# Second-layer attentions of a two-layer decoder: score pairs as one stream across calls, maxima scheduled further ahead, three context buffers, and PSUM split 4 + 2 + 2

## What was changed

One stream of score pairs over all calls: a call's last value sums are issued beside the next call's first scores, and yT leaves ScalarE's list between two pairs. The value sums alternate between banks 6 and 7, which takes one bank from the side units (three become two). Own calls now do 12 units and con calls 52 of the call after next (0 and 36 before; 8 in sa, 0 before). Side units may stand at every place of a call; the projection of the last batch is spread over the places of a batch's first call. The preparation in xa moves by some calls, the context's queries and keys have three buffers, the loads are reordered, and the projection's turned y lies in the normed x.

```diff
@@ -51,7 +51,7 @@
 SW = 4 * SH
 
 
-LEAD = 36
+LEAD_SELF, LEAD_OWN, LEAD_CON = 8, 12, 52
 
 
 E, F = 8, 1024
@@ -1401,21 +1401,24 @@
     def cleared(self, pe):
         pe.wait_ge(self.s_const, self.buffers + 2)
 
+    def buffer(self, b, g):
+        return (b * NG + g) % self.buffers
+
     def load(self, sp, b, g):
-        u = g % self.buffers
+        u = self.buffer(b, g)
         Split.load_queries(sp, self.dq, b, g, self.q[u], self.loaded[u])
         Split.load_keys(sp, self.dk, b, g, self.k[u], self.loaded[u])
 
     def loads_until(self, b, g):
-        return (b * (NG // self.buffers) + g // self.buffers + 1) * Split.LOADS * 16
+        return ((b * NG + g) // self.buffers + 1) * Split.LOADS * 16
 
 
 class Call:
 
 
     def __init__(self, n, b, kind, g, pair0):
-        self.n, self.b, self.kind, self.g, self.u, self.pair0 = n, b, kind, g, g % kind.buffers, pair0
-        self.beside = [[] for _ in range(2 * (kind.U + 2))]
+        self.n, self.b, self.kind, self.g, self.u, self.pair0 = n, b, kind, g, kind.buffer(b, g), pair0
+        self.beside = [[] for _ in range(2 * kind.U)]
 
 
 class Plan:
@@ -1424,7 +1427,7 @@
 
 
 
-    GAP = 4
+    GAP, OUT = 4, 8
 
     def __init__(self, kinds, lead, prep_head, prep_at):
 
@@ -1455,27 +1458,30 @@
                 end = max(end, at["max", c.n + 2, 0] + lead(c))
             own, count, done = stream[done:end], end - done, end
             extra = list(prep_at.get(c.n, ()))
-            b, at_b = divmod(c.n, self.per)
-            if b and at_b == 0:
-                extra = [("y", b - 1, 0)] + [("py", b - 1, h) for h in range(KD)] \
-                    + [("px", b - 1, a) for a in range(TT // 2)] + extra
             for i, unit in enumerate(extra):
                 own.insert((i + 1) * count // (len(extra) + 1) + i, unit)
-            places, first = len(c.beside), 4
-            last = places - 4
             if c.n:
-                c.beside[first].append(("out", c.n - 1, 0))
+                c.beside[self.OUT].append(("out", c.n - 1, 0))
             for i, unit in enumerate(own):
-                c.beside[first + i * (last - first) // len(own)].append(unit)
-        self.tail = [("out", self.NC - 1, 0), ("y", B - 1, 0)] + [("py", B - 1, h) for h in range(KD)] \
-            + [("px", B - 1, a) for a in range(TT // 2)]
+                c.beside[i * len(c.beside) // len(own)].append(unit)
+            if c.b and c.n % self.per == 0:
+                late = self.project_of(c.b - 1)
+                for i, unit in enumerate(late):
+                    c.beside[self.OUT + 1 + i * (len(c.beside) - self.OUT - 1) // len(late)].append(unit)
+        self.tail = [("out", self.NC - 1, 0)] + self.project_of(B - 1)
         order = self.head + [u for c in self.calls for place in c.beside for u in place] + self.tail
+        self.pairs = [(c, s) for c in self.calls for s in range(c.kind.U)]
         self.index = {}
         for unit in order:
             if unit[0] in ("max", "turn", "out", "prep", "py", "px"):
                 self.index[unit] = len(self.index)
 
 
+    @staticmethod
+    def project_of(b):
+        return [("y", b, 0)] + [("py", b, h) for h in range(KD)] + [("px", b, a) for a in range(TT // 2)]
+
+
 class Attention:
 
 
@@ -1488,7 +1494,7 @@
 
 
 
-    PAIRS, SIDES, PROBS = 2, 3, 4
+    PAIRS, SIDES, PROBS = 2, 2, 4
     SCALE = HD ** -0.5
     LINKS = 4
 
@@ -1607,14 +1613,14 @@
     def pe_values(self, pe, c, kt):
         _, kn = c.kind.tiles[kt]
         lo, hi = self.span(c, kt)
-        if kt == 0 and c.n:
-            pe.wait_ge(self.s_yT, c.n)
+        if kt == 0 and c.n > 1:
+            pe.wait_ge(self.s_yT, c.n - 1)
         if kt == 0 and c.g == 0:
             self.freed(pe, self.prep.last_value(c))
         pair = c.pair0 + 2 * kt
         pe.wait_ge(self.weighed, pair + 2)
         for h in range(4):
-            mm = pe.matmul(self.bank[h * SH:h * SH + HD + 1, 7, lo:hi], c.kind.V[c.b % 2][0:kn, kt, 4 * c.g + h, :],
+            mm = pe.matmul(self.bank[h * SH:h * SH + HD + 1, 6 + c.n % 2, lo:hi], c.kind.V[c.b % 2][0:kn, kt, 4 * c.g + h, :],
                            self.pr[0:kn, (pair + h // 2) % self.PROBS, h % 2, 0:hi - lo], start=kt == 0,
                            stop=kt == len(c.kind.tiles) - 1, skip_group_check=True)
         mm.then_inc(self.summed, 1)
@@ -1624,14 +1630,17 @@
             self.pe_unit(pe, unit)
         cleared(pe)
         pe.wait_ge(self.s_clean, 1)
-        for c in self.calls:
-            for s in range(c.kind.U + 2):
-                if s < c.kind.U:
-                    self.pe_scores(pe, c, s)
+        pairs = self.plan.pairs
+        for p in range(len(pairs) + 2):
+            if p < len(pairs):
+                c, s = pairs[p]
+                self.pe_scores(pe, c, s)
                 for unit in c.beside[2 * s]:
                     self.pe_unit(pe, unit)
-                if s % 2 and s >= 3:
-                    self.pe_values(pe, c, (s - 3) // 2)
+            if p % 2 and p >= 3:
+                before, sb = pairs[p - 3]
+                self.pe_values(pe, before, sb // 2)
+            if p < len(pairs):
                 for unit in c.beside[2 * s + 1]:
                     self.pe_unit(pe, unit)
         for unit in self.plan.tail:
@@ -1691,7 +1700,7 @@
                                     src[:, :, :, 0:HD], bc(self.rec[:].unsqueeze(3), [P, TT, 4, HD]), ALU.mult), unit)
 
     def dve_run(self, dve):
-        dve.memset(self.bank[:, 7, :], 0.0).then_inc(self.s_clean, 1)
+        dve.memset(self.bank[:, 6:8, :], 0.0).then_inc(self.s_clean, 1)
         for unit in self.plan.head:
             self.dve_unit(dve, unit)
         for c in self.calls:
@@ -1712,6 +1721,8 @@
             self.free(act.activation(c.kind.q[c.u][Heads.ROWS:Heads.FULL, step, :],
                                      self.side_bank(self.plan.index[unit])[Heads.ROWS:Heads.FULL], ACT.Copy), unit)
         elif what == "py":
+            if step == 0:
+                self.filled(act, ("prep", min(i + self.project.ahead, B - 1), self.prep.TURN - 1))
             self.filled(act, unit)
             self.free(act.activation(self.project.yT[:, step, :], self.side_bank(self.plan.index[unit]), ACT.Copy),
                       unit)
@@ -1730,19 +1741,29 @@
         act.activation(self.pr[0:kn, pair % self.PROBS, :, 0:hi - lo], self.bank[0:kn, r:r + 2, 0:hi - lo],
                        ACT.Exp, scale=self.SCALE).then_inc(self.weighed, 1)
 
+    def act_yT(self, act, c):
+        act.wait_ge(self.summed, (c.pair0 + c.kind.U) // 2)
+        if c.n:
+            self.filled(act, ("out", c.n - 1, 0))
+        act.activation(self.yT[:], self.bank[:, 6 + c.n % 2, :], ACT.Copy).then_inc(self.s_yT, 1)
+
     def act_run(self, act):
         for unit in self.plan.head:
             self.act_unit(act, unit)
-        for c in self.calls:
-            for s in range(c.kind.U + 2):
-                if s < c.kind.U:
-                    self.act_exp(act, c, s)
-                for unit in c.beside[2 * s] + c.beside[2 * s + 1]:
+        pairs = self.plan.pairs
+        for p in range(len(pairs) + 2):
+            if p < len(pairs):
+                c, s = pairs[p]
+                self.act_exp(act, c, s)
+                for unit in c.beside[2 * s]:
                     self.act_unit(act, unit)
-            act.wait_ge(self.summed, (c.pair0 + c.kind.U) // 2)
-            if c.n:
-                self.filled(act, ("out", c.n - 1, 0))
-            act.activation(self.yT[:], self.bank[:, 7, :], ACT.Copy).then_inc(self.s_yT, 1)
+            if p % 2 and p >= 3:
+                before, sb = pairs[p - 3]
+                if sb == before.kind.U - 2:
+                    self.act_yT(act, before)
+            if p < len(pairs):
+                for unit in c.beside[2 * s + 1]:
+                    self.act_unit(act, unit)
         for unit in self.plan.tail:
             self.act_unit(act, unit)
 
@@ -1760,10 +1781,11 @@
 class Project:
 
 
-    def __init__(self, nc, k, sb, sem, name):
-
-        self.k = k
-        self.w, self.bias, self.yT = sb(f"{name}_w", [P, KD, D]), sb(f"{name}_b", [P, D]), sb(f"{name}_yT", [P, KD, T])
+    def __init__(self, nc, k, sb, sem, name, ln, ahead):
+
+        self.k, self.ahead = k, ahead
+        self.w, self.bias = sb(f"{name}_w", [P, KD, D]), sb(f"{name}_b", [P, D])
+        self.yT = ln.xn[:].rearrange("p t n -> p (t n)").rearrange("p (h t) -> p h t", h=KD)
         self.s_w, self.s_b = sem(f"{name}_w"), sem(f"{name}_b")
 
     def load(self, sp, w, bias):
@@ -1859,6 +1881,8 @@
         elif kind == "scale":
             if n:
                 at.filled(dve, ("prep", n - 1, self.TURN - 1))
+            if n > at.project.ahead:
+                at.filled(dve, ("px", n - 1 - at.project.ahead, TT // 2 - 1))
             self.ln.scale(dve, n, n)
         elif kind == "sums":
             dve.wait_ge(self.s_pool, n * self.POOL + 1)
@@ -1962,8 +1986,8 @@
             prep_at[4 * b - 6] = [("sums", b, 0)]
```

(35 more changed lines are left out.)

## The program it belongs to

```python
def _L1_attn_ref(x, Wqkv, bqkv, Wproj, bproj, qn_w, kn_w):      # "sa"
    qkv = x @ Wqkv.T + bqkv
    q, k, v = ...                                  # q and k rms-normed per head
    attn = jax.nn.softmax(jnp.einsum('bhsd,bhtd->bhst', q, k) * scale, axis=-1)
    out = jnp.einsum('bhst,bhtd->bhsd', attn, v)
    return out.transpose(0, 2, 1, 3).reshape(B, S, D) @ Wproj.T + bproj

def _L1_xattn_ref(x, cross_input, ...):                         # "xa"
    att = jnp.where(causal, jnp.einsum('bhqd,bhkd->bhqk', q, k) * scale, -jnp.inf)
    y = jnp.einsum('bhqk,bhkd->bhqd', jax.nn.softmax(att, axis=-1), v)      # "own"
    attc = jnp.einsum('bhqd,bhkd->bhqk', qc, kc) * scale                    # 1601 context keys
    y = y + jnp.einsum('bhqk,bhkd->bhqd', jax.nn.softmax(attc, axis=-1), vc) # "con"
    return y.transpose(0, 2, 1, 3).reshape(x.shape[0], T, C) @ Wp + bp
...
    x = x + _L1_attn_ref(_layernorm(x, axis=-1), ...)
    x = x + _L1_xattn_ref(_layernorm(x, axis=-1), ctx_512, ...)
```

## Where the time went without the edit

| what | before |
|---|---|
| median of three runs | 3459.59 us |
| profiled execution: its own time / its span | 3472.35 us / 3470.6 us |
| TensorE busy over the span | 2854.9 us (82%) |
| VectorE busy | 1894.3 us (55%) |
| ScalarE busy | 1230.9 us (35%) |
| mean granted clock of TensorE | 0.895 |
| stretch 2300 to 2400 us (xa): TensorE / VectorE / ScalarE busy, granted clock | 94.61 / 63.25 / 58.34 us, 0.95 |
| stretch 2400 to 2500 us (xa): the same | 86.76 / 70.00 / 46.81 us, 0.90 |

### Profiler output for the unedited kernel

How to read it: one execution, slowest core, us unless ns; L and a number is a source line. 1 busy time by engine, 2 the same in 40 slices (tenths; PEclk the granted TensorE clock), 3 DMA queues, 4 the chain that set the end, 5 groups by cost and what they waited for, 6 DMA issues and landing times. The chain is left out here.

```text
span 3470.6 us, 40642 instructions
## 1 busy us (share of the span) xinstructions
PE 2854.9 (82%) x15166; PEld 1596.9 (46%) x15166; DVE 1894.3 (55%) x3652; ACT 1230.9 (35%) x1832; POOL 486.8 (14%) x267
## 2 busy tenths in 40 slices
PE   4888887887789749996478785999899889988868
PEld 3555555555565538885223323333333333333236
DVE  5677667776322421112466653666656656666475
ACT  1223222322121102221044561454555555655620
POOL 3000000000000042221532306212021120200000
PEclk8999999999899959998679997798999999899989
DMA  1000000000000246663221203232221312221000
GB/s 42 10 16 17 14 11 17 17 14 3 27 10 9 69 160 182 182 182 95 67 73 55 64 19 104 76 84 65 48 66 45 77 43 60 65 48 29 1 26 25
DMA packets 124193, 192.49 MB, mean 55 GB/s; under 512 B 15624, under 2 KB 102928, under 8 KB 118160
## 3 DMA queue, kind: packets, MB, share of 16 engines
q1 hardware_dynamic: 115888, 180.29, 18.6%
q0 software_dynamic: 8160, 10.26, 1.7%
HBM read 134.98 MB, written 55.53 MB: 55 GB/s over the span
## 5 line engine op out<-in xcount | busy, mean ns | idle before, releaser
L1648 DVE TENSOR_REDUCE xa_at_part<-xa_bank 128x1 f32<-128x400 f32 (+5 forms) x1280 | 637.4, 550 | 238.3 <-PE xa_bank L1580 171.9
L1730 ACT ACTIVATE xa_at_pr<-xa_bank 128x1024 f32<-128x1024 f32 (+4 forms) x544 | 497.1, 947 | 390.7 <-PE xa_bank L1603 243.1
L1580 PE MATMUL xa_bank<-xa_con_k,xa_con_q 96*128 96x400 bf16 (+1 forms) x1024 | 333.1, 364 | 57.5 <-DVE xa_at_part L1648 12.6
L1598 PE MATMUL xa_bank<-xa_con_q,xa_con_k 99*128 99x512 bf16 (+1 forms) x832 | 256.6, 395 | 9.2 <-ACT xa_at_pr L1730 8.3
L1580 PEld LDWEIGHTS xa_bank<-xa_con_k,xa_con_q 96*128 96x128 bf16 x1024 | 98.3, 99 | 341.7 <-DVE xa_at_part L1648 158.3
L1617 PE MATMUL xa_bank<-xa_at_pr,xa_con_V 128*17 128x512 f32 (+1 forms) x1664 | 220.6, 598 | 0.6 <-ACT xa_at_pr L1730 0.6
L1316 ACT ACTIVATE ex_hT<-ex_bank,ex_b 128x256 f32<-128x256 f32 x184 | 87.1, 473 | 295.6 <-PE ex_bank L1166 295.5
L1648 DVE TENSOR_REDUCE sa_at_part<-sa_bank 128x1 f32<-128x512 f32 x256 | 160.5, 681 | 15.0 <-PE sa_bank L1580 14.6
L1166 PE MATMUL ex_bank<-ex_xsT,ex_W 128*128 128x256 f32 x736 | 165.5, 384 | 0.9 <-DVE ex_xsT L1260 0.9
L1178 PE MATMUL ex_bank<-ex_W,ex_hT 128*128 128x256 f32 x736 | 162.7, 379 | 0.0
L1730 ACT ACTIVATE sa_at_pr<-sa_bank 128x1024 f32<-128x1024 f32 x128 | 127.0, 1024 | 76.0 <-PE sa_bank L1598 75.8
(11 more groups left out here) (406 smaller groups left out, 4936.2 us busy)
## 6 DMA issues: line engine op xcount, KB each, us to landing
ex_W<-in_ex_w SPq DMA_DIRECT2D x46, 1024.0 KB, 7.1
con_k_parts<-xa_parts SPq DMA_DIRECT2D x24, 400.2 KB
xa_con_k<-con_k_parts SPq DMA_DIRECT2D x16, 600.4 KB, 8.1
ga_w<-in_ga_w SPq DMA_DIRECT2D x16, 448.0 KB
xa_con_k<-con_k_parts SPq DMA_DIRECT2D x16, 400.2 KB, 10.0
sa_q_parts<-sa_parts SPq DMA_DIRECT2D x48, 128.0 KB
sa_sa_q<-sa_q_parts SPq DMA_DIRECT2D x16, 384.0 KB, 3.9
own_q_parts<-xa_parts SPq DMA_DIRECT2D x48, 128.0 KB
```

What stands on the lines that cost most here:

```text
L1580: mm = pe.matmul(dst[:, 0:N], c.kind.q[c.u][0:Heads.ROWS, h, t * P:(t + 1) * P], c.kind.k[c.u][0:Heads.ROWS, h, at:at + N], start=True, st ...
L1598: mm = pe.matmul(self.bank[0:kn, 2 * (pair % self.PAIRS) + a, 0:hi - lo], c.kind.k[c.u][0:Heads.FULL, 2 * pp + a, at:at + kn], c.kind.q[c. ...
L1648: self.free(dve.reduce_max(self.part[i % 2][:, t, h, chunk:chunk + 1], self.side_bank(self.plan.index[unit])[:, 0:N], axis=AX), unit)
L1730: act.activation(self.pr[0:kn, pair % self.PROBS, :, 0:hi - lo], self.bank[0:kn, r:r + 2, 0:hi - lo], ACT.Exp, scale=self.SCALE).then_inc( ...
```

## Timing with the edit

Run time went up by 3.5%.

| | before | after |
|---|---|---|
| median | 3460.77 us (same chip as after) | 3582.09 us (3578.79 to 3583.33) |
| ratio to before, 95% interval | 1 | 1.0348 [1.033, 1.0366] |
| span of the profiled execution | 3470.6 us | 3577.1 us |
| VectorE / TensorE busy | 1894.3 / 2854.9 us | 1979.1 / 2878.6 us |
| mean granted clock | 0.895 | 0.906 |

A forecast was written before the change was run, and what follows sets the result against it. Both attentions were taken as bound by the order in which TensorE, VectorE and ScalarE hand banks to each other; gains of 56 + 82 + 15 less 24 made 129 us, so 3330 us, range 3250 to 3425 us.

The forecast's parts named there:

- I take 0.5 us a call, 24 us: Side banks, three to two: TensorE waits sooner for a turn's bank held by ScalarE; a cost of 24 us.
- strongest rival: Two side banks: each of 1536 maxima waits 0.12 us more, 184 us, giving 3515 us; chance of slower 0.11.
- The drain at each call's end goes: Call ends: value sums, yT and first exponentials no longer stand in line; 1.7 us for each of 48 calls, 82 us.
- the projection was spread over a call: Projection: spreading it over places gains some 15 us.
- 12 maxima move into the con call: xa: own call loses 5.9 us, con call gains 2.4 us; 3.5 us a pair, 56 us in 16.

## Looking back

### Why the prediction was wrong

A gain of 129 us was forecast (3330 us, faster), and the kernel became 121 us slower. The main cause is the third side bank, given away to the value sums. A side bank is a PSUM bank through which TensorE hands short results on; most of them are maxima, each one matmul of TensorE and one reduction of VectorE. A call is the attention of four heads: an own call over the 512 own keys, a con call over the 1601 keys of the context. sa and xa are the two attentions that were changed. With two side banks instead of three and nothing else changed, the kernel before went from 3460 to 3681.66 us; with three given back to the changed kernel, at one bank of value sums, it took 3385.45 us, against 3582.01 us with two and one. By itself the bank is worth 197 us in the changed kernel, at the same granted clock (0.908 and 0.910), and 222 us in the kernel before, where the granted clock in xa also fell, from 0.92 to 0.85.

**The step that failed: "I take 0.5 us a call, 24 us" for the lost bank.** It was priced by the turns alone (maxima turned into rows of the queries, which ScalarE copies out). The banks' main load is the 1536 maxima, and each holds its bank for 1.01 us in a con call: 0.38 us from its matmul to its reduction, 0.56 us of reduction, 0.07 us back to TensorE. With two banks TensorE can't go past a maximum until the one two units back is reduced, and since it works in order, the scores and value sums behind it wait too. 31 such waits, 12.4 us, stood in a con call of 45.3 us; with three banks there were 14, 4.5 us, and the call took 38.9 us (waits of 0.85 us that stand behind value sums are left out of both). With reductions over half of the columns, two banks left as they were, the kernel took 3467.12 us: the length of the reductions is on the path, though that run doesn't tell holding a bank from VectorE's own pace. The prediction named just this as its strongest rival, 0.12 us more for each maximum; measured are 196.6 / 1536 = 0.13 us over both attentions, and 0.12 us in a con and an own call without preparation (62.6 us with two banks, 53.3 us with three, 80 maxima). The mechanism was seen, and its price came out right, though the prediction shows no working for it. The error was to give it the small chance: VectorE waited 238.3 us for TensorE in front of its reductions before the change, and that was read as room. But VectorE can stand idle for want of a filled bank: with two banks it did so for 0.69 us in each round of five maxima, with three for 0.25 us.

The Trainium skill, "PSUM — Partial Sum Buffer", section "PSUM bank collisions raise a hardware error", says that two engines may not touch the same bank on the same partitions at once, not even at other columns of it. No run here tried it. The kernel holds a bank through the whole reduction in any case, since the next maximum writes the same columns.

**"The drain at each call's end goes": about right in the sum, its parts not told apart.** A call's value sums, ScalarE's copy of them (yT) and the next call's first exponentials should no longer stand in line, and the projection was spread over a call; this was priced at 82 + 15 = 97 us. With three side banks, one bank of value sums and the maxima shared out as before (36 and 44 to an own and a con call), the kernel took 3370.32 us, 89 us below before. That run also holds the moved preparation and the third context buffer, which were not tried alone, and side units at every place of a call. The gain was not the even 1.7 us a call that was forecast for the drain: in the last batch, which prepares nothing, a con and an own call together fell from 63.2 to 56.2 us, 3.5 us a call; the first batch, which prepares the next, fell from 285.5 to 271.8 us in eight calls, 1.7 us a call. So the sum came out near, but not by the even drain that was reckoned with; that it is so near is in part luck. The second value bank, which was to allow this, adds nothing: 3582.09 us with two, 3582.01 us with one. The yT copy stands two score pairs before the next call's first value sums, so one bank is free in time.

**"12 maxima move into the con call", a gain of 56 us: near where nothing is prepared, wrong in the whole.** The lead sets how many maxima of the call after next a con call does; 52 moves the 12, 40 leaves them in the own call. At three side banks, a lead of 52 against 40 cost 15 us (3385.45 against 3370.32 us); at two, 18 us. Between yT copies of the last batch, which prepares nothing, an own and a con call together fell from 18.4 + 37.8 = 56.2 us to 14.4 + 38.9 = 53.3 us, 2.9 us where 3.5 were forecast. That batch gained 9.0 us (193.6 to 184.6 us). But each of the other three, which prepare the next, lost 7 to 8 us; the first rose from 271.8 to 279.9 us, and its con call with the value projections alone went from 49.0 to 57.2 us. The preparation uses the same side banks and the same places as the maxima, so a likely reading is that the con call had no room for both; no run took the two apart. The room was read off VectorE's idle time over the whole of xa; what fills the con calls of three batches out of four was not counted.

**The sum as measured:** -89 us for the stream with all that moved beside it, +15 us for the lead, +197 us for the bank: +123 us, where the change measured 121. Each term is the difference of two neighbouring runs, so the sum has to come out and confirms nothing by itself; in another order the terms would be others, as the bank's 222 us in the kernel before shows.

### What to carry to other kernels

Before a PSUM bank is taken from a ring (banks used in a fixed round), take two things from the timeline. One is a full round of a bank, from a matmul to the next into the same bank, divided by the banks that are left. That alone would have warned of nothing here: 1.01 / 2 = 0.505 us a maximum is no slower than the reduction itself, 0.56 us. The other is the longest stretch in which the producer does something else, here the value sums of 1.05 us: the filled banks have to keep the consumer at work through it, or it runs dry and the in-order producer then waits for it in its turn. Five maxima took 3.49 us with two banks and 2.88 us with three. Try the smaller ring alone in the old kernel first; it is one constant. And ask of a second buffer which wait it ends: here the one that it was meant for was already hidden by two score pairs.

### What the runs showed of the hardware

A reduction that reads PSUM has a large fixed part, so halving its columns doesn't halve it. The two forms (the changed kernel, and the one that reduces half of the columns; VectorE's groups by form):

```profile
L1657 DVE TENSOR_REDUCE xa_at_part<-xa_bank 128x1 f32<-128x400 f32 x768 | 423.7, 572 | 184.9 <-PE xa_bank L1586 174.8
```
```profile
L1657 DVE TENSOR_REDUCE xa_at_part<-xa_bank 128x1 f32<-128x200 f32 x1024 | 350.4, 363 | 377.8 <-PE xa_bank L1586 376.9
```

572 ns for 400 columns and 363 ns for 200: 1.05 ns a column, and 154 ns that don't depend on the columns. The Trainium skill, "VectorE: DVE Perf Modes", section "The TRN2 errata — SBUF-src ops pay a fixed extra latency per instruction", gives 120 cycles plus one a column at 0.96 GHz for a read of PSUM, as an estimate 542 and 333 ns. The trace agrees with the slope and has 30 ns more at either size.

Halving the columns took 306 us off VectorE's busy time in both attentions (672.7 - 428.4 in xa, 164.4 - 102.2 in sa), and the kernel's time fell by 115 us only: most of what was shortened had not been on the path.
